# Chunks 5 to 8 as one group of four chunks with 8 KB rows, own products from iteration 9 on in banks 0 and 1, gating by halves

### What does this kernel compute?

```python
# layer 0
gate = one_hot(argmax(softmax(x_norm @ Wn + bn + gumbel)))[:, 1]        # 0 or 1 for each node
view2 = (adj * gate[:, None] * gate[None, :]) @ x_norm
fg = sigmoid(concat([x_norm, view2]) @ Wg + bg)
l0 = layernorm(fg * (x_norm @ W1 + b1) + (1 - fg) * (view2 @ W2 + b2) + x)
x = layernorm(x + l0)
# layer 1
xt = logmap0(proj(mobius_add(proj(mobius_matvec(weight, x)), hyp_bias)))
h = expmap0(relu(logmap0(proj(expmap0(adj @ xt)))))
out = layernorm(x + h)
```

### Which lines change?

The pairs (5, 6) and (7, 8) become one group of four chunks, gathered from a second panel of the `wide` input with rows of 8 KB; it uses all four banks, as chunks 1 to 4 do. The selected units now lie in iterations 2 to 12 instead of 2 to 14. The own products begin in iteration 9 instead of 7, when banks 0 and 1 are free; the plan deals them out as 0, 1, 2, 3 in iterations 9 to 12, 4 and 5 in iteration 13, 6 in 14, 7 and 8 in 15, and 9, 10, 11 in 16 to 18. `XT` has four buffers instead of three. The sums of a four-chunk group are gated in two halves, the first as soon as the first half of the last unit is done, and the next group's halves wait for the gating of the banks they write. The last own product is ordered by bank, and the first half of the result is taken when bank 0 is done. The event tables and the step at which they are exchanged (after iteration 14) stay.

```diff
-GROUPS = ((0,), (1, 2, 3, 4), (5, 6), (7, 8), (9, 10), (11,))
+GROUPS = ((0,), (1, 2, 3, 4), (5, 6, 7, 8), (9, 10), (11,))
 WIDE = 1
-BANK = {1: 2, 2: 3, 3: 1, 4: 0}
-GATE_ORDER = (0, 3, 4, 1, 2, 5, 6, 7, 8, 9, 10, 11)
+WIDE2 = 2
+BANK = {0: 0, 1: 2, 2: 3, 3: 1, 4: 0, 5: 2, 6: 3, 7: 1, 8: 0, 9: 2, 10: 3, 11: 2}
+GATE_ORDER = tuple(range(12))
+XTS = 4
 WHOLE_UNITS = (2, 5, 8, 11)
 WHOLE_WIDE = (0, 1, 2, 11, 23)
-TAIL_OWN = 14
-OWN_AFTER = {7: 3, 12: 4}
+WHOLE_WIDE2 = (2, 5, 8, 11, 14, 17, 20, 23)
+OWN_PLAN = {9: ((0, 2),), 10: ((1, 2),), 11: ((2, 2),), 12: ((3, 1),), 13: ((4, 0), (5, 0)), 14: ((6, 0),), 15: ((7, 0), (8, 0)),
+    16: ((9, 0),), 17: ((10, 0),), 18: ((11, 0),)}
+TAIL_WAIT = {15: 6, 16: 6, 17: 0, 18: 0}
...
-PAIR_UNITS = (5, 4, 5, 4, 4, 5, 5, 4)
-SINGLE_UNITS = 3
+SHARES = {5: 7, 6: 6, 7: 6, 8: 5, 9: 5, 10: 5, 11: 4, 12: 4}
...
-GATE_AFTER = (1, 2, 2, 2, 2, 3)
+GATE_AFTER = {(0, 0): 1, (1, 0): 1, (1, 1): 3, (2, 0): 1, (2, 1): 3, (3, 0): 2, (4, 0): 3}
...
-    share.update({5 + i: count for i, count in enumerate(PAIR_UNITS)})
-    share.update({13: SINGLE_UNITS, 14: SINGLE_UNITS})
+    share.update(SHARES)
     for c in range(2, LAST_C + 1):
         start[c] = len(steps)
         mine, coming = coming[:share.get(c, 0)], coming[share.get(c, 0):]
-        q = own_at(c, nch)
-        if q is not None:
-            own = [("own", c, 2 * q + i) for i in (0, 1)]
-            after = OWN_AFTER.get(c, 2)
-            mine = mine[:after] + own + mine[after:]
-        wait = TAIL_OWN if c > 14 else 0
+        for q, after in reversed(OWN_PLAN.get(c, ())):
+            mine[after:after] = [("own", c, 2 * q + i) for i in (0, 1)]
+        wait = TAIL_WAIT.get(c, 0)
...
-    BEFORE_GROUP = {g: GATED[4] if g == WIDE + 1 else GATED[GROUPS[g - 1][0]] if len(GROUPS[g]) == 1 else GATED[GROUPS[g - 1][-1]]
-                    for g in range(WIDE + 1, len(GROUPS))}
+    BEFORE_GROUP = {(2, 0): GATED[2], (2, 1): GATED[4], (3, 0): GATED[6], (4, 0): GATED[9]}
...
-    WHOLE = {n for n, (kind, g, k) in enumerate(UNITS) if kind in ("dense", "own") or (k in WHOLE_WIDE if g == WIDE else k in WHOLE_UNITS)}
+    WHOLE = {n for n, (kind, g, k) in enumerate(UNITS) if kind in ("dense", "own") or k in (WHOLE_WIDE if g == WIDE else WHOLE_WIDE2 if g == WIDE2 else WHOLE_UNITS)}
...
-        XT = sb("XT", [P, 3, CW])
+        XT = sb("XT", [P, XTS, CW])
...
-            return PS[:, BANK.get(f, f % 2), :]
+            return PS[:, BANK[f], :]
...
+            def wide_panel(g):
+                return (g - WIDE) * N * GW
...
-                        if g == WIDE:
-                            last = pick(out, wide, k)
+                        if g in (WIDE, WIDE2):
+                            last = pick(out, wide, k, wide_panel(g))
...
+            def pick_extra2(d):
+
+                for i, t in enumerate(EXTRA[d]):
+                    if i:
+                        pool.wait_ge(extra_used[d], i)
+                    elif d:
+                        pool.wait_ge(extra_used[d - 1], len(EXTRA[d - 1]))
+                    pick(SPARE[:, :, :].rearrange("p s c -> p (s c)"), wide, t, wide_panel(WIDE2)).then_inc(extra_in[d], 16)
...
-                    if back >= 3:
-                        dve.wait_ge(S["used"], OWN_DONE[back - 3])
+                    if back >= XTS:
+                        dve.wait_ge(S["used"], OWN_DONE[back - XTS])
                     for t in range(BLK):
                         dve.wait_ge(S["scaled"], BLK * back + t + 1)
-                        last = v.scalar_tensor_tensor(out=XT[:, back % 3, blk(t)], in0=HB[:, :], scalar=small["beta"][:, t:t + 1],
+                        last = v.scalar_tensor_tensor(out=XT[:, back % XTS, blk(t)], in0=HB[:, :], scalar=small["beta"][:, t:t + 1],
...
-                    dve.wait_ge(S["used"], 2 * NT)
-                    v.tensor_copy(TAKEN[o][:, 0:OW], PS[:, 2 + o, 0:OW]).then_inc(S["s2_taken"], 1)
+                    dve.wait_ge(S["used"], 2 * NT - 2 + 2 * o)
+                    v.tensor_copy(TAKEN[o][:, 0:OW], PS[:, o, 0:OW]).then_inc(S["s2_taken"], 1)
...
-            def gate(g):
-                for f in sorted(GROUPS[g], key=GATED.get):
-                    dve.wait_ge(S["used"], 2 * LAST[g] + 2)
+            def gate(g, part):
+                halves = len(GROUPS[g]) // 2 if g in (WIDE, WIDE2) else len(GROUPS[g])
+                for f in GROUPS[g][part * halves:(part + 1) * halves]:
+                    dve.wait_ge(S["used"], 2 * LAST[g] + 1 + (part if g in (WIDE, WIDE2) else 1))
                     dve.wait_ge(S[f"gb_in{f % 4}"], 16 * (f // 4 + 1))
                     v.tensor_tensor(GBB[f % 4][:, :], bank(f), GBB[f % 4][:, :], ALU.mult).then_inc(S["s1_gated"], 1)
                     advance()
 
-            gate_at = {STEPS.index(2 * LAST[g] + 1) + GATE_AFTER[g]: g for g in range(len(GROUPS))}
+            gate_at = {STEPS.index(2 * LAST[g] + 1) + GATE_AFTER[g, part]: (g, part) for g, part in GATE_AFTER}
...
+            def extra_product2(d):
+
+                for i, t in enumerate(EXTRA[d]):
+                    pe.wait_ge(extra_in[d], 16 * (i + 1))
+                    for j, acc in enumerate(sums(WIDE2)):
+                        last = p.matmul(acc, XGF[:, t, :], SPARE[:, j // 2, j % 2 * CW:(j % 2 + 1) * CW], start=False, stop=False)
+                    last.then_inc(extra_used[d], 1)
...
-                        pe.wait_ge(S["s1_gated"], GATED[2])
+                        pe.wait_ge(S["s1_gated"], GATED[8])
+                    if q == NCH - 1:
+
+                        if t == 1:
+                            wait_loaded(pe, n + 1)
+                        i, start = t // 2, t % 2 * 2
+                        for tile in (start, start + 1):
+                            at = 2 * n - k % 2 * 2 + tile
+                            last = p.matmul(PS[:, i, 0:OW], XT[:, q % XTS, blk(tile)], loaded(at)[:, i * OW:(i + 1) * OW],
+                                            start=False, stop=tile == BLK - 1)
+                        last.then_inc(S["used"], 1)
+                        return
                     for i in (0, 1):
-                        last = p.matmul(PS[:, 2 + i, 0:OW], XT[:, q % 3, blk(t)], loaded(m)[:, i * OW:(i + 1) * OW],
-                                        start=q == 0 and t == 0, stop=q == NCH - 1 and t == BLK - 1)
+                        last = p.matmul(PS[:, i, 0:OW], XT[:, q % XTS, blk(t)], loaded(m)[:, i * OW:(i + 1) * OW],
+                                        start=q == 0 and t == 0, stop=False)
...
-                        if g != WIDE and h == 0:
-                            pe.wait_ge(S["s1_gated"], BEFORE_GROUP[g])
+                        if (g, h) in BEFORE_GROUP:
+                            pe.wait_ge(S["s1_gated"], BEFORE_GROUP[g, h])
...
-            "wide": adj_t[:, CW:CW + GW],
+            "wide": np.concatenate([adj_t[:, CW:CW + GW], adj_t[:, CW + GW:CW + 2 * GW]], axis=0),
```

More of the change, by code:

```diff
@@ L102, in chunk_at @@
     return c - SHIFT if SHIFT <= c <= nch + SHIFT - 1 else None
-def own_at(c, nch):
-    return chunk_at(c - 3, nch)
 def work(nch):
@@ L213, in build @@
         HY2 = sb("HY2", [P, CW])
-        JUNK = sb("JUNK", [P, 2 * CW], BF16)
+        JUNK = sb("JUNK", [P, CW], BF16)
         IW = sb("IW", [P, P + 2])
@@ L655, in one @@
                     if d >= 2:
-                        pool.wait_ge(extra_used[d - 2], g - WIDE)
+                        pool.wait_ge(extra_used[d - 2], len(EXTRA[d - 2]) - 1 + g - WIDE)
                         if len(EXTRA[d]) == 2:
-                            pool.wait_ge(extra_used[d - 1], g - WIDE)
+                            pool.wait_ge(extra_used[d - 1], len(EXTRA[d - 1]) - 1 + g - WIDE)
                     for t in EXTRA[d]:
@@ L725, in _ @@
                             when_wide(pool, selected, SURE, SURE + 1, pick_wide(1))
+                        elif f == WIDE2:
+                            pool.wait_ge(S["used"], 2 * LAST[f - 1] + 2)
+                            when_more(pool, selected, 0, 1, pick_extra2)
                         else:
@@ L730, in _ @@
                         when_wide(pool, selected, SURE + 1, NB, pick_wide(m % 2))
-                    if kind == "selected" and f != WIDE and m == 2 * LAST[f] + 1:
+                    if m == 2 * LAST[WIDE2]:
+                        when_more(pool, selected, 1, len(EXTRA), pick_extra2)
+                    if kind == "selected" and f > WIDE2 and m == 2 * LAST[f] + 1:
                         when_more(pool, selected, 2, len(EXTRA), pick_extra(f))
@@ L886, in result @@
                     for t in range(OB):
-                        last = a.activation(JUNK[:, blk(o * BLK + t)], RELU[o][:, blk(t)], ACT.Square, accum_out=SR[:, o, OB + t:OB + t + 1])
+                        last = a.activation(JUNK[:, blk(t)], RELU[o][:, blk(t)], ACT.Square, accum_out=SR[:, o, OB + t:OB + t + 1])
                     last.then_inc(S["sq3"], 1)
@@ L1268, in _ @@
                 if at in gate_at:
-                    gate(gate_at[at])
```

(4 more changed lines are left out.)

### What does the profiler show before the change?

One profiled execution on the slowest core, in us unless ns is written; L12 is line 12 of the kernel. 1 busy time (PEld: TensorE's weight loads), 2 busy tenths in 40 slices (PEclk: granted clock), 3 DMA queues, 4 the chain that ended last, 5 costly groups with the idle time before them and its releaser, 6 DMA issues. The chain is left out here.

```text
span 536.5 us, 6284 instructions; the slowest of 8 cores (523.7 to 536.5 us)
## 1 busy us (share of the span) xinstructions
PE 445.1 (83%) x1695; PEld 287.0 (53%) x1695; DVE 343.3 (64%) x1320; ACT 287.6 (54%) x613; POOL 274.6 (51%) x258
## 2 busy tenths in 40 slices
PE   6748999988889768989899999799998889762960
PEld 3536544446557545665576666366665556441530
DVE  3778892037478646786777766687684866365435
ACT  5658650036467142756476756465745663645532
POOL 4311203678738625675764857388748882032102
PEclk9555899999999969999999999999999998877985
DMA  8399798999999995799895969688968581903000
GB/s 207 96 336 344 218 299 274 278 297 344 336 333 326 256 332 202 220 274 325 250 308 152 334 222 339 197 302 224 318 235 284 157 282 33 340 22 118 1 1 30
DMA packets 40060, 126.68 MB, mean 236 GB/s; under 512 B 5201, under 2 KB 13442, under 8 KB 35154
## 3 DMA queue, kind: packets, MB, share of 16 engines
q0 software_dynamic: 17344, 73.74, 42.1%
q1 hardware_dynamic: 20450, 48.62, 29.5%
q10 hardware_dynamic: 2224, 3.83, 1.9%
HBM read 118.94 MB, written 7.23 MB: 235 GB/s over the span
## 5 line engine op out<-in xcount | busy, mean ns | idle before, releaser
L1036 DVE TENSOR_TENSOR AL<-A,AH 128x1024 fp32r<-128x1024 f32 x94 | 113.7, 1236 | 49.1 <-ACT AH L797 33.6
L797 ACT ACTIVATE AH<-A 128x1024 fp32r<-128x1024 f32 x94 | 95.1, 1047 | 45.4 <-DMA A<-in_wide_dram,NODE 35.8
L623 POOL DMA_INDIRECT A<-in_panels_dram,NODE x72 | 85.6, 1189 | 48.5 <-PE PS L1393 20.4
L1321 PE MATMUL PS<-AH,XGH 128*128 128x512 f32 x188 | 69.8, 446 | 28.3 <-DVE AL L1036 26.3
L1363 PE MATMUL PS<-A,XT 128*128 128x384 f32 x192 | 69.3, 512 | 2.7 <-DVE XT L1185 2.7
L1393 PE MATMUL PS<-A,XGF 128*128 128x512 f32 x152 | 69.7, 593 | 0.7 <-DVE GB L1260 0.7
L1321 PEld LDWEIGHTS PS<-AH,XGH 128*128 128x128 f32 x188 | 34.3, 193 | 51.5 <-DVE AL L1036 38.6
L1323 PE MATMUL PS<-AL,XGH 128*128 128x512 f32 x188 | 61.5, 402 | 0.0
L1325 PE MATMUL PS<-AH,XGL 128*128 128x512 f32 x188 | 60.8, 398 | 0.0
L683 POOL TENSOR_TENSOR r_rs<-r_v,NHALF 128x4 f32<-128x4 f32 x24 | 29.8, 1241 | 47.6 <-DVE r_v L953 46.6
L1363 PEld LDWEIGHTS PS<-A,XT 128*128 128x128 f32 x192 | 38.0, 202 | 28.6 <-issue 9.5
(11 more groups left out here) (237 smaller groups left out, 808.2 us busy)
## 6 DMA issues: line engine op xcount, KB each, us to landing
A<-in_near_dram SPq DMA_DIRECT2D x24, 768.0 KB, 9.3
A<-in_dense_dram SPq DMA_DIRECT2D x12, 1024.0 KB, 12.3
xg_scratch<-PICK SPq DMA_DIRECT2D x12, 256.0 KB
GB<-gate_scratch SPq DMA_DIRECT2D x12, 256.0 KB
XNT<-xnt_scratch SPq DMA_DIRECT2D x12, 256.0 KB
XR<-in_x_dram SPq DMA_DIRECT2D x12, 256.0 KB
XALL<-in_x_dram SPq DMA_DIRECT2D x2, 1024.0 KB, 10.9
A<-in_panels_dram,NODE POOLq DMA_INDIRECT x72
```

Of the source, the lines that this page charges most:

```text
L623: return pool.indirect_dma_start(out=out, out_offset=None, in_=source, in_offset=rows, element_offset=offset)
L797: a.activation(high(m), loaded(m), ACT.Copy).then_inc(S["hi"], 1)
L1036: v.tensor_tensor(low(m), loaded(m), high(m).bitcast(F32), ALU.subtract).then_inc(S["lo"], 1)
L1321: p.matmul(acc, hi, high(m)[:, cols], start=start, stop=False)
```

### How fast was the old version?

| | before |
|---|---|
| median of 3 runs | 539.05 us (538.85 to 539.39) |
| the profiled execution's own time | 538.29 us |
| its span, the slowest core (core 0) | 536.5 us |
| spans of the 8 cores | 523.7 to 536.5 us |
| PE busy | 445.1 us, 83% of the span |
| VectorE busy | 343.3 us, 64% |
| ScalarE busy | 287.6 us, 54% |
| GpSimd busy | 274.6 us, 51% |
| moved by DMA | 126.68 MB, 40,060 packets |

### What happened to the run time?

The edit cost 0.99% of the run time.

| | before | after |
|---|---|---|
| median of 7 runs each | 539.39 us (537.92 to 541.73) | 545.06 us (541.60 to 545.89) |
| ratio to before | | 1.0099, 95% interval 1.0072 to 1.0125 |
| span of the slowest core | 536.5 us (core 0) | 543.2 us (core 1) |
| PE busy | 445.1 us | 453.4 us |
| VectorE, ScalarE busy | 343.3, 287.6 us | 344.9, 288.1 us |

The change makes the kernel 1.0% slower; 523 us were forecast.

What follows compares the result with a forecast made beforehand. TensorE was taken to bound the kernel up to the last gating, the stages' small operations the tail. 49 us earlier less 40 us leaves 9; 9 + 4 + 3 = 16 us gained, so 523 us, with 511 to 538 us.

Steps and rivals of the forecast that it cites:

- the halved packets: Gathers in the part up to the last gating: halved packets count for nothing, as PE is the limit there.
- first step: Part bound by PE, up to chunk 11's gating: with work moved out, the last gating comes some 49 us earlier.
- the own products of chunks 4 to 7: They leave the part bound by PE: four times 16 records of 486 ns, 7.8 us each, make 31 us.
- the stage work of two iterations: It leaves the part bound by PE with the own products: an estimate of 7 us of PE for each iteration.
- 40 us for iterations 13 and 14: Price of these iterations now belonging to the tail: about 23 us for the first, about 17 us for the second.
- 7 us for the boundaries between groups: Boundaries between groups: one goes, which saves 4 us; gating by halves shortens the others, some 3 us in all.
- nine tenths busy: PE's assumed busy share ahead of the last gating, used to turn the PE work that leaves into 49 us.
- The 4 us for the boundary that goes: Near 340 to 350 us, at such a boundary, PE was busy 3.41 and 2.52 of 5 us, losing 4 us.
- The early take of bank 0: At the end of the kernel: taking bank 0 early saves under 1 us, not counted in the sum.
- way to the other side: Iterations 13, 14 and 15, at the tail's lower clock, each take 8 us more than counted: 547 us; slower had 0.14.

### Why was the prediction wrong?

**The main cause of the measured loss.** The changed kernel took 545.06 us against 539.39, because the rows of tile 24 of the new group come too late. Tile 24 is the one tile of selected nodes beyond the 24 that are gathered as a rule. Its rows are asked for four units before the group's end, behind the gathers for the ring of slots; seven of eight cores stand 3.4 to 7.2 us for them, and PE then runs at a lowered clock. With nothing changed but the place of that request, four units earlier, the kernel took 539.11 us, 1.0007 times the time before. The prediction did not look at the transfer of these rows at all: of transfers it said only that the halved packets count for nothing, as PE is the limit. In a part bound by PE, a transfer that comes late is a stop of PE.

**Why there was no gain to lose.** The forecast was 16 us. Its first step let the last gating (chunk 11's) come 49 us earlier, since 45 us of PE work would leave the part ahead of it: the own products of chunks 4 to 7 (31 us) and the stage work of two iterations (14 us). It charged 40 us for iterations 13 and 14, which then belong to the tail, and added 7 us for the boundaries between groups. (45 us at nine tenths busy are 50, not 49; that slip is small.) Measured as the median of the cores, the last gating came 27 us earlier, at 430.1 instead of 457.2 us, and 33 us earlier, at 423.9, where the late rows were cured. From it to the front stage of chunk 11 it was then 38.4 and 40.2 us instead of 4.9, a loss of 33 and 35 us. So even without the late rows the two sides cancel. The step that failed is the first one, the size of the PE work that leaves the part up to the last gating: 31 us on core 0 and not 45. From the first gating to the last, PE's busy time on core 0 was 316.18 us before, 287.97 us after, and 285.57 us with the rows asked for early (busy us of all engines, then of the own products alone, PE and its weight loads, before and after):

```profile
106.40:459.30 352.90, 316.18 (x1194) 211.01 (x1194) 240.88 (x707) 197.14 (x377) 227.89 (x188) 0.98 0.82 265
102.00:431.60 329.60, 287.97 (x1076) 192.25 (x1076) 223.01 (x616) 183.42 (x341) 193.40 (x156) 0.97 0.86 269
105.70:426.50 320.80, 285.57 (x1077) 192.54 (x1078) 225.84 (x617) 183.65 (x341) 190.49 (x155) 0.98 0.85 275
106.40:459.30 352.90, 43.57 (x128) 23.83 (x128) 0.98 0.82 265
102.00:431.60 329.60, 21.95 (x65) 12.27 (x66) 0.97 0.86 269
```

The terms one by one, and then the part as a whole:

- The own product was sized at 7.8 us a chunk, 16 records of 486 ns each. Before, the 192 records together occupied PE for 69.3 us, so a chunk takes 5.8. Of the 43.6 us of own products ahead of the last gating 22.0 are left: 22 us went, not 31. The records overlap: at the end of the changed kernel 16 of them stand in 5.40 us. The Trainium skill's page "Perfetto Trace Analysis", section "Tensor Engine Instruction (MATMUL, LD_WEIGHTS)", says that the end of a TensorE record is estimated and not observed; this trace agrees in that lengths of 486 ns do not add up.
- The stage work ahead of the last gating, its five lines taken together, fell from 63.2 to 53.6 us on core 0: 10 us, not 14.
- The 4 us for the boundary that goes were read at the wrong boundary. The idle time from 340 to 350 us stands behind the gating of chunks 7 and 8, at 338.3 us, and that boundary stays. The one that goes is behind chunks 5 and 6, which are gated at 265.6 us; there PE was busy 4.31 of 5 us, an idle time of 0.7 us:

```profile
L1260 DVE TENSOR_TENSOR GB<-PS,GB x2: 680/686/692, 265.6 to 266.2; 128x512 f32<-128x512 f32 x2
265.00:270.00 5.00, 4.31 (x22) 1.00 0.86 261
```

- The sum is safer over a stretch that both kernels share. Chunk 11's front stage starts in iteration 15 in both kernels, so what counts is all of iterations 5 to 14. Only one own product in eight leaves them (chunk 7's). On core 0 PE was busy there for 234.0 us before and 234.8 us after: work was moved within the part, not out of it. The length went from 256 to 269 us, so PE's idle time rose from 22 to 34 us; 5 us of that is the wait for tile 24. With the extra rows asked for early PE was busy there for 230.2 of 261 us, and 31 us were idle.
- Iterations 13 and 14 became empty of selected units and still took 37.4 us. The forecast had 40, so this price was seen. Taking more work out of them is of no use: with the own products in them cut, which took 8 us off PE's busy time, they took 39 instead of 40 us on core 0. With the old groups and only the units dealt out to iteration 12, the kernel took 550.05 us, 1.0213 times before: that dealing alone is a loss of 11 us.

**What held.** PE was busy for nine tenths of iterations 5 to 12 (191 of 205 us before and 205 of 229 us after, on core 0), and without the late rows the last gating moved by about what left PE: 31 us of busy time and 33 us of time on core 0. That about 40 us would pass in iterations 13 and 14 held as well: it was 37.4. From the first gating to the front stage of chunk 1, where the four-chunk group of before is now gated in halves and in a new order, 102.0 became 99.0 us; the two were not separated. Of the 7 us that the forecast put on the boundaries, these 3 us are seen, and the rest is not. The early take of bank 0 was put under 1 us; from the last own product to the end the median core went from 23.4 to 22.5 us, which no run isolates.

The forecast's way to the other side came near with 547 us, but by luck. It wanted iterations 13, 14 and 15 to take 8 us more each than counted; 13 and 14 took 37.4 us where 40 were counted, and from the front stage of chunk 11 to the last own product it was 47.0 us after 47.3 before.

**The ledger** (medians): 24 us more in iterations 5 to 12, of which 6 go with the early rows; 12 us back in 13 and 14; 4 us back in iterations 2 to 4 and at the end. Without the late rows these come out at about nothing, as the 539.11 us show. The loss of 11 us by dealing with the old groups cannot be set against a gain by the rest of the change: with the four-chunk group kept, the rows early and the units dealt out to iteration 14 again, the kernel was not faster but took 544.36 us. What the group, the banks, the later own products and the halves do one by one was not measured.

One thing comes with the group however the units are dealt. Chunk 5's front stage begins iteration 9, so all 24 units of the group must be done in iterations 5 to 8, where 18 selected units and two own products stood before. With the rows early these four iterations took 106.7 and 107.6 us in the two dealings, against 95.6 before. With the dealing to iteration 14, iterations 9 to 12 then held 12 selected units and six own products instead of 18 and four, and took 107.6 us against 110.8 before: what went in ahead did not come back behind.

**What stays open.** That last figure fits a length that follows the chain of stages as much as PE, but how the two divide there was not isolated. Nor is it known why the slowest core of that kernel lies 5 us behind that of before (542.0 against 537.0 us on average) while its median core lies 1 us behind. Another order of the events in iterations 13 and 14 was not run either.

### What carries over to other kernels?

Before taking credit for work that leaves a stretch, fix the next point that both kernels must reach in the same iteration and compare the engine's busy time up to that point: if it is the same, only idle time and the clock can change the length. When gathered rows get wider or a group longer, go through every rare transfer (remainder tiles, spare buffers) and put its request as far ahead as the queue before it is deep. Size a run of matmuls by the busy time of the group divided by its pieces, never by the mean length of a record. And before crediting the idle time at a boundary, check by its gating that it is the boundary which goes.

### What did the runs show of the hardware?

- A short stop of PE costs more than its length. Where PE stood 5.25 us, the granted clock of the 7 us around the stop was 0.70, and the eight records behind it took 5.65 us that take 3.59 us when PE comes without a stop; single records show up to 1220 ns against 592 ns, about a factor of two, as between the two levels of 1.2 and 2.4 GHz. The Trainium skill's page "TensorE: Matmul & The Clock Gate", section "What's actually happening", calls the half clock the default state of a clock gate; the traces agree in the two levels.
- With work taken off PE its clock was lower. With own products cut from two iterations, 8 us of busy time, the granted clock there went from 0.86 to 0.74 on core 0, and it was lower on all eight cores (0.65 to 0.75 against 0.85 to 0.95); the stretch took 39 us instead of 40.
- Rows that were asked for at 286.5 us behind the ring's gathers were used from 303.6 us on, as soon as they were there. In these 17 us the core's DMA engines moved 4.71 MB, of which 3.12 MB were on the queue of the gathers; the rows themselves are 1 MB. Asked for at 274.8 us, the same rows were there when PE came to them at 299.6 us.
